# One look-up equality of a product-key expert stage made on ScalarE instead of VectorE

## What was changed

On tiles 0 to 2 the equality of side 0 is made by ScalarE: 16 distances |rank - k| and one rectifier, 1 - distance. It starts when VectorE has written the ranks `first`. The product with `topf` stays on VectorE, behind the next tile's first keys and first six groups of positions. TensorE's identity matmuls of side 0 come later in its program, and `row_numbers` moves behind the first half of the column one-hots. The last tile keeps its order. The two equality buffers change places.

```diff
--- before.py
+++ after.py
@@ -985,7 +985,7 @@
     return last
 
 
-def ranks_of_pairs(nc, then, cand, val, cf, ab, val_ready, most, unit, per_unit):
+def ranks_of_pairs(nc, then, cand, val, cf, ab, val_ready, first_ready, most, unit, per_unit):
 
     TS, STT = nc.vector.tensor_scalar, nc.vector.scalar_tensor_tensor
     ci, cg = cf[:, 6, :].bitcast(U32), cf[:, 7, :].bitcast(U32)
@@ -1017,7 +1017,9 @@
     then(TS(cg, ci, 3, None, ALU.logical_shift_right))
     TS(g1, cg, -1.0, 0.0, ALU.add, ALU.max)
     then(STT(out=own, in0=ci, scalar=float(NP0), in1=ci, op0=ALU.is_lt, op1=ALU.mult))
-    then(STT(out=first, in0=ci_v, scalar=-float(NP0 + NP1 - FK // 2), in1=g1_v, op0=ALU.add, op1=ALU.max))
+    first_of_tile = STT(out=first, in0=ci_v, scalar=-float(NP0 + NP1 - FK // 2), in1=g1_v, op0=ALU.add, op1=ALU.max)
+    first_of_tile.then_inc(first_ready[0], 1)
+    nc.vector.wait_ge(*first_ready)
     then(STT(out=rest_v, in0=first, scalar=-8.0, in1=ci_v, op0=ALU.mult, op1=ALU.add))
     then(STT(out=second, in0=rest_v, scalar=-8.0, in1=own_v, op0=ALU.add, op1=ALU.max))
 
@@ -1634,6 +1636,7 @@
         unit = sb("f_unit", [P, QTILES])
         per_unit = sb("f_per_unit", [P, QTILES])
         minus_row = sb("f_minus_row", [P, P // 4])
+        minus_k = sb("f_minus_k", [P, FK])
         hi = sb("f_hi", [P, P], FP16)
         col = sb("f_col", [P, P], FP16)
         pickT = sb("f_pickT", [P, 2, P], FP16)
@@ -1642,8 +1645,8 @@
         rowhot = sb("f_rowhot", [P, P // PAIR, P, PAIR], FP16)
         colhot = sb("f_colhot", [P, P // PAIR, NC, PAIR], FP16)
 
-        eq1 = bench[:, NC * P:].bitcast(FP16).rearrange("p (j n) -> p j n", j=K)
-        eq = (cf[:, :, :].rearrange("p a n -> p (a n)").bitcast(FP16).rearrange("p (j n) -> p j n", j=K), eq1)
+        eq0 = bench[:, NC * P:].bitcast(FP16).rearrange("p (j n) -> p j n", j=K)
+        eq = (eq0, cf[:, :, :].rearrange("p a n -> p (a n)").bitcast(FP16).rearrange("p (j n) -> p j n", j=K))
         colw = sb("f_colw", [P, 2, P // PAIR, NC, PAIR], FP16)
         gel = room.rearrange("p (c n) -> p c n", n=P)
         wd = bench[:, 0:NC * P].rearrange("p (c n) -> p c n", n=P)
@@ -1661,6 +1664,10 @@
         sim_ready = sem("f_sim_ready")
         sim_copied = sem("f_sim_copied")
         chain = sem("f_chain")
+        first_ready = sem("f_first_ready")
+        minus_k_ready = sem("f_minus_k_ready")
+        first_apart = sem("f_first_apart")
+        first_equal = sem("f_first_equal")
         pick_ready = sem("f_pick_ready")
         pickT_ready = sem("f_pickT_ready")
         pickT_copied = sem("f_pickT_copied")
@@ -1743,11 +1750,13 @@
                     pe.wait_ge(w_copied, t * NW)
                 for n in range(WPARTS):
                     mm = nc.tensor.transpose(ps_p[:, n * P:(n + 1) * P], spart[:, n, :], identb[:, :])
-                for side in (1, 0):
-                    pe.wait_ge(pick_ready, 2 * t + 2 - side)
-                    for j in range(K):
-                        mm = nc.tensor.matmul(ps_k[side], eq[side][:, j, :], identb[:, :], start=(j == 0), stop=(j == K - 1))
-                    mm.then_inc(pickT_ready, 1)
+                picks_of(t, 1)
+
+            def picks_of(t, side):
+                pe.wait_ge(pick_ready, 2 * t + 2 - side)
+                for j in range(K):
+                    mm = nc.tensor.matmul(ps_k[side], eq[side][:, j, :], identb[:, :], start=(j == 0), stop=(j == K - 1))
+                mm.then_inc(pickT_ready, 1)
 
             def weights(t, groups=range(NW)):
                 pe.wait_ge(pickT_copied, 3 * t + 2)
@@ -1794,8 +1803,17 @@
                         if t > 0:
                             result(t - 1, range(before_picks(t)))
                         pick_transposes(t)
+                    if t == 0 and g == picks_after(t) + 2:
+                        picks_of(t, 0)
                 if t + 2 < QTILES:
                     key_scores(t + 2)
+                first_at = before_picks(t)
+                if 0 < t < QTILES - 1:
+
+                    first_at += 6
+                    result(t - 1, range(before_picks(t), first_at))
+                if t > 0:
+                    picks_of(t, 0)
                 if t == QTILES - 1:
                     result(t - 1, range(before_picks(t), BEFORE_WEIGHTS))
                     weights(t, range(BY_COPY))
@@ -1803,7 +1821,7 @@
                     weights(t, range(BY_COPY, NW))
                     continue
                 if t > 0:
-                    result(t - 1, range(before_picks(t), NC))
+                    result(t - 1, range(first_at, NC))
                 weights(t)
             result(QTILES - 1)
 
@@ -1816,6 +1834,20 @@
                     act.wait_ge(sim_used, t - 1)
                 for hf in range(2):
                     nc.scalar.copy(sim[:, hf * FH:(hf + 1) * FH, :].rearrange("p g k -> p (g k)"), ps_s[:, hf, :]).then_inc(sim_copied, 1)
+
+            def first_distances(t, numbers):
+                if 0 in numbers:
+                    act.wait_ge(first_ready, t + 1)
+                if t == 0:
+                    act.wait_ge(minus_k_ready, 1)
+                for k in numbers:
+                    far = nc.scalar.activation(eq[0][:, k, :], ab[:, 0, :], ACT.Abs, bias=minus_k[:, k:k + 1])
+                if K - 1 in numbers:
+                    far.then_inc(first_apart, 1)
+
+            def first_rectified(t):
+                act.wait_ge(first_apart, t + 1)
+                nc.scalar.activation(eq[0], eq[0], ACT.Relu, bias=1.0, scale=-1.0).then_inc(first_equal, 1)
 
             def copy_picks(t):
                 if t > 0:
@@ -1873,13 +1905,19 @@
                                    ps_w[:, g % 2, :].rearrange("p (n c) -> p n c", c=NC)).then_inc(w_copied, 1)
 
             act.wait_ge(tables_in, TABLES * 16)
+            nc.scalar.activation(minus_k[:, :], iota[:, :, 0], ACT.Copy, scale=-1.0).then_inc(minus_k_ready, 1)
             for t in range(QTILES):
                 copy_topf(t)
                 for g in range(NH):
                     gelu(t, g)
                     if g == 0 and t + 1 < QTILES:
                         copy_scores(t + 1)
+                    if 0 < t < QTILES - 1 and g == picks_after(t) - 1:
+                        first_distances(t, range(4))
                     if g == picks_after(t):
+                        if t < QTILES - 1:
+                            first_distances(t, range(4 if t else 0, K))
+                            first_rectified(t)
                         copy_picks(t)
                 if t < QTILES - 1:
                     rows(t)
@@ -1920,10 +1958,13 @@
 
                     dve.wait_ge(pickT_copied, 3 * t)
                 dve.wait_ge(topf_copied, t + 1)
-                for side in (1, 0):
+                for side in (1, 0) if t == QTILES - 1 else (1,):
                     then(TT(eq[side], ab[:, side:side + 1, :].to_broadcast([P, K, FH * K]), iota[:, 0:K, :], ALU.is_equal))
-                    eqr = eq[side].rearrange("p j (k h) -> p j k h", h=FH)
-                    TT(eqr, eqr, topf[:, side, :, :].unsqueeze(2).to_broadcast([P, K, K, FH]), ALU.mult).then_inc(pick_ready, 1)
+                    keys_of_members(side)
+
+            def keys_of_members(side):
+                eqr = eq[side].rearrange("p j (k h) -> p j k h", h=FH)
+                TT(eqr, eqr, topf[:, side, :, :].unsqueeze(2).to_broadcast([P, K, K, FH]), ALU.mult).then_inc(pick_ready, 1)
 
             def by_pair(v, width):
 
@@ -1943,7 +1984,8 @@
 
                 then(TS(hi[:, :], pickT[:, 1, :], float(NC), None, ALU.is_ge))
                 then(STT(out=col[:, :], in0=hi[:, :], scalar=-float(NC), in1=pickT[:, 1, :], op0=ALU.mult, op1=ALU.add))
-                row_numbers(t)
+                if t == QTILES - 1:
+                    row_numbers(t)
 
             def one_hots(t):
                 for half in range(2):
@@ -1952,6 +1994,8 @@
                     shape = [P, P // PAIR // 2, NC, PAIR]
                     TT(colhot[:, pairs, :, :], steps2[:, 0:NC, :].unsqueeze(1).to_broadcast(shape),
                        by_pair(col[:, toks], NC), ALU.is_equal).then_inc(hot_parts, 1)
+                    if t < QTILES - 1 and half == 0:
+                        row_numbers(t)
                     dve.wait_ge(hot_parts, 2 * t + half + 1)
                     for n in range(WPARTS):
                         last = TT(colw[:, n, pairs], colhot[:, pairs, :, :], by_pair(wpart[:, n, toks], NC), ALU.mult)
@@ -1987,11 +2031,13 @@
 
                     then(pair_sums(nc, top, cand), carry=True)
                     then(best_sums(nc, cand, val), carry=True)
-                ranks_of_pairs(nc, then, cand, val, cf, ab, val_ready, most[:, :], unit[:, t:t + 1], per_unit[:, t:t + 1])
+                ranks_of_pairs(nc, then, cand, val, cf, ab, val_ready, (first_ready, t + 1), most[:, :], unit[:, t:t + 1], per_unit[:, t:t + 1])
                 look_up(t)
                 if t + 1 < QTILES:
                     first_keys(t + 1)
```

(2 more changed lines are left out.)

## What the kernel has to compute

```python
inv = jax.lax.rsqrt(jnp.mean(x * x, axis=-1, keepdims=True) + EPS)
x_norm = x * inv * norm_w
q = (x_norm @ wq).reshape(B, T, HEADS, 2, DIM_KEY)          # HEADS 8, DIM_KEY 128
sim = jnp.einsum('bthpd,hkpd->pbthk', q, keys)               # 64 keys a side
s1, i1 = jax.lax.top_k(sim[0], K)                            # K 16
s2, i2 = jax.lax.top_k(sim[1], K)
all_idx = (i1[..., :, None] * NUM_KEYS + i2[..., None, :]).reshape(B, T, HEADS, K * K)
all_scores = (s1[..., :, None] + s2[..., None, :]).reshape(B, T, HEADS, K * K)
final_scores, pk = jax.lax.top_k(all_scores, K)
final_idx = jnp.take_along_axis(all_idx, pk, axis=-1)
wd = expert_down[final_idx]
wu = expert_up[final_idx]
hidden = jnp.einsum('btd,bthkd->bthk', x_norm, wd)
hidden = jax.nn.gelu(hidden, approximate=False)
hidden = hidden * jax.nn.relu(final_scores)
out = jnp.einsum('bthk,bthkd->btd', hidden, wu)
```

## The kernel as it stood

| | |
|---|---|
| Time before, median of 3 | 529.52 us (528.94 to 534.14) |
| The profiled execution | 530.73 us, span of its slowest core 528.9 us |
| Spans of the 8 cores | 522.0 to 528.9 us |
| Granted TensorE clock, mean by core | 0.925 to 0.941 |
| TensorE matmul busy | 486.1 us (92%) |
| VectorE busy | 457.9 us (87%) |
| ScalarE busy | 347.4 us (66%) |
| GpSimd busy | 223.2 us (42%) |

### Its profile

How to read it: one execution, slowest core, us unless ns; L and a number is a source line. 1 busy time by engine, 2 the same in 40 slices (tenths; PEclk the granted TensorE clock), 3 DMA queues, 4 the chain that set the end, 5 groups by cost and what they waited for, 6 DMA issues and landing times. The chain is left out here.

```text
span 528.9 us, 12670 instructions; the slowest of 8 cores (522.0 to 528.9 us)
## 1 busy us (share of the span) xinstructions
PE 486.1 (92%) x4646; PEld 411.1 (78%) x4646; DVE 457.9 (87%) x1590; ACT 347.4 (66%) x607; POOL 223.2 (42%) x266
## 2 busy tenths in 40 slices
PE   7979999999999999999999996992999899498977
PEld 5458888888888888888789785681997898497866
DVE  4868989999999999988988597999999999998950
ACT  1547888888888888888445542249729844954900
POOL 4178777777777777772252000100710710341200
PEclk9999999999999999999998785796799899689969
DMA  7233222222222222165494000000000000000000
GB/s 223 78 84 72 43 41 50 47 46 48 46 47 48 47 47 46 29 210 201 160 335 187 1 1 0 2 2 0 4 0 1 13 2 2 12 1 2 1 12 10
DMA packets 12682, 29.11 MB, mean 55 GB/s; under 512 B 4044, under 2 KB 6348, under 8 KB 11980
## 3 DMA queue, kind: packets, MB, share of 16 engines
q1 hardware_dynamic: 12620, 28.30, 19.3%
HBM read 18.72 MB, written 1.05 MB: 37 GB/s over the span
## 5 line engine op out<-in xcount | busy, mean ns | idle before, releaser
L315 PE MATMUL g_ps<-g_trig_r,b_uv 128*128 128x512 f32 x384 | 112.5, 401 | 0.0
L544 DVE CUSTOM_DVE_ANT_0 b_sx<-g_ps,b_odd 128x512 f32<-128x512 f32 x128 | 83.1, 687 | 14.7 <-ACT b_odd L444 13.4
L577 DVE TENSOR_TENSOR b_pT<-g_ps,b_pT 128x512 f16<-128x512 f32 x128 | 81.7, 680 | 0.8 <-ACT b_pT L455 0.8
L455 ACT CAST b_pT<-g_ps 128x512 f16<-128x512 f32 x128 | 68.8, 589 | 19.2 <-PE g_ps L326 19.2
L315 PEld LDWEIGHTS g_ps<-g_trig_r,b_uv 128*128 128x128 f32 x384 | 67.6, 188 | 11.0
L448 ACT ACTIVATE b_probs<-b_sx,b_nmax 128x1024 f32<-128x1024 f32 x64 | 74.2, 1159 | 1.2 <-DVE b_nmax L548 1.0
L326 PE MATMUL g_ps<-g_ident,b_probs 128*128 128x128 f32 x512 | 68.6, 277 | 0.4 <-DVE b_pT L577 0.3
L2030 POOL TENSOR_TENSOR g_bench<-g_room,g_bench 128x512 f32<-128x512 f32 x24 | 30.1, 1293 | 84.7 <-ACT g_bench L1872 84.7
L1735 PE MATMUL f_ps_h<-g_xrT,g_dn 128*128 128x128 f32 x512 | 60.6, 281 | 0.6 <-ACT g_room L1859 0.6
L1735 PEld LDWEIGHTS f_ps_h<-g_xrT,g_dn 128*128 128x128 f32 x512 | 59.8, 197 | 1.3 <-ACT g_room L1859 0.8
L326 PEld LDWEIGHTS g_ps<-g_ident,b_probs 128*128 128x128 f32 x512 | 54.9, 140 | 1.9 <-ACT b_probs L448 1.7
(11 more groups left out here) (236 smaller groups left out, 945.2 us busy)
## 6 DMA issues: line engine op xcount, KB each, us to landing
g_ks<-g_room SPq DMA_DIRECT2D x64, 64.0 KB, 2.4
g_dn<-in_f_dnT_dram SPq DMA_DIRECT2D x1, 4096.0 KB, 18.6
g_up<-in_f_up_dram SPq DMA_DIRECT2D x1, 4096.0 KB, 30.2
g_qv<-g_km SPq DMA_DIRECT2D x64, 32.0 KB
g_bench<-in_f_wqT_dram SPq DMA_DIRECT2D x1, 2048.0 KB, 9.3
g_room<-in_cross_dram SPq DMA_DIRECT2D x1, 2005.0 KB, 8.7
a_x<-in_x_dram SPq DMA_DIRECT2D x4, 256.0 KB, 5.0
g_qu<-g_xrT SPq DMA_DIRECT2D x32, 32.0 KB, 2.0
```

What stands on the lines that cost most here:

```text
L315: nc.tensor.matmul(ps_s[:, s % 2, w, :], uv[:, u, pu, w, q], trig_r[:, pt, w, :], start=(n == 0), stop=False)
L455: nc.scalar.copy(pT[:, s % RING, 0, 4 * g:4 * g + 4, :], ps_t[:, g, :].rearrange("p (j n) -> p j n", j=4)).then_inc(hi_done, 1)
L544: nc.vector.tensor_tensor_reduce(out=sx[:, s % 2, n * PAIRS:(n + 1) * PAIRS], in0=ps_s[:, s % 2, 0, :], in1=odd[:, s % 2, :], scale=SCALE, ...
L577: nc.vector.tensor_tensor(pT[:, s % RING, 1, keys_of, :], ps_t[:, g, :].rearrange("p (j n) -> p j n", j=4), pT[:, s % RING, 0, keys_of, :] ...
```

## On the chip

The edit cost 2.5% of the run time.

The kernel takes 544.12 us (median of 4 executions, 542.64 to 545.12) against 529.63 us before (528.94 to 534.14). The ratio is 1.0252, with a 95% interval of 1.0198 to 1.0306: 14.5 us slower, where 538.4 us was forecast. The kernel got slower, as forecast, and the loss of tile 0 came out close to the forecast; the size lies outside the range of 533.0 to 542.0, since parts of the loss behind tile 0 had been priced too low or at nothing.

The account below looks back on a forecast made before the run. The prediction took VectorE to bound the expert stage, with only the last tile's end belonging to TensorE. Losses of 4.1 (tile 0), 2.8 (tile 1) and 2 us (tile 2) summed to 8.9 us, giving 538.4 us, range 533.0 to 542.0.

Parts of the forecast that it names:

- the loss of tile 0: Tile 0: VectorE waits 5.2 us for ScalarE's rectifier; column numbers start near 353.9, not 349.8, 4.1 us lost.
- the kind of chain that follows: ScalarE after tile 0's equality: GELUs 4 to 7, row distances, copies and next tile's GELUs slip, the first by about 5 us.
- the term of tile 1: Tile 1: rectifier ends at 402.8, VectorE ready at 398.8; numbers start near 404.1 instead of 397.2, 2.8 us more.
- the row numbers' move behind half of the column work: Row numbers follow half the column work, so ScalarE's rows start later again; estimated 2 us more in tile 2.
- Tile 2 and tile 3: Estimated 2 us more in tile 2; nothing in tile 3, which keeps both equalities on VectorE.
- The strongest way to the other side: ScalarE's results precede VectorE's six positions: 3.5 us less work, end at 526.0 us; faster by over 1% given 0.04.

## Looking back

### Why the prediction was right in its direction and too small in its size

**The main cause.** ScalarE's equality is ready too late for VectorE, and the delay of tile 0 comes back, larger, in tile 1. VectorE, which sets the time up to the last tile, stood idle 4.86 us in tile 0, 8.73 us in tile 1 and 0.43 us in tile 2 before its product with the equality, 14.0 us in all, for 1.2 us of work saved in each tile. By the medians over eight cores its column numbers (the first step behind the product, `f_col`) start 3.5 us late in tile 0 and 9.6 us late in tile 1. With tile 0 alone done as in the kernel before, they start 1.5 us late in tile 1, and the *median core* (the median span of the cores at a mean granted clock of 0.925 or more) went from 538.8 back to 531.0 us: 7.8 of the 13.5 us that the change had put on it.

**The second cause is the order that came with the change, and the two overlap.** With the equality back on VectorE in every tile and only the new order kept, the column numbers of tile 1 started 1.2 us late, but the median core was still 8.7 us behind the kernel before. So the late equality costs 4.8 us that the order alone does not cost, and not 8 or more: without it the wait before tile 1's row numbers (`f_row`, which need side 0's picks, the sums over 16 identity matmuls) grows from 2.4 to 4.5 us, and VectorE has the equalities to do again.

**Right: tile 0.** The forecast said that ScalarE starts the equality only after its fourth GELU, ends it near 352.6 us, and makes VectorE 4.1 us late at the column numbers. Measured, with 0.83 us taken off since the stage starts that much later after the change: the rectifier ended at 353.07 - 0.83 = 352.2 us and VectorE was 354.47 - 349.97 - 0.83 = 3.7 us late. The cost of 16 distances and a rectifier, 6.7 us, was read off the distances and the rectifier that ScalarE already made for its row one-hots, and held.

**Right: the kind of chain that follows.** ScalarE's GELUs, row distances and weight copies slip and reach the next tile. **Wrong: its length, and with it the term of tile 1.** The forecast let ScalarE's chain slip by 5 us and gave tile 1 2.8 us more. The eighth GELU of tile 1 slipped by 400.50 - 391.61 - 0.83 = 8.1 us and tile 1 cost 407.93 - 397.35 - 0.83 - 3.7 = 6.1 us. The missing 3 us came from TensorE in tile 0, whose clock the forecast had not counted: it waits 3.9 us for side 0's product, its granted clock falls from 1.00 to 0.50 (from 2.4 to 1.2 GHz), and the 16 identity matmuls take 1.74 us instead of 1.06 and the last two groups of hidden values 5.94 us instead of 3.8. With 64 matmuls of no use put into the gap the clock stayed at 1.00, the eighth GELU of tile 1 slipped by 4.8 us, the forecast's 5, the column numbers of tile 1 started 2.4 us earlier than in the change, and the median core gained 2.0 us; the slowest core gained 0.7 us, inside its spread. The Trainium skill, TensorE: Matmul & The Clock Gate, section Why this matters for your kernels, says to leave no idle gaps between bursts of matmuls, since they put the clock back to its lower level; the trace agrees, 1.00 before the gap and 0.50 behind it.

**Wrong: the wait before the row numbers was priced at nothing.** The forecast took the row numbers' move behind half of the column work only as a delay for ScalarE. In tile 1 TensorE makes side 0's picks behind `key_scores` (3.65 us) and six result columns (2.75 us), though the product is ready by the end of `key_scores`, and VectorE waits 2.36 us. With the six columns put behind the picks, the wait is gone and the median core gains 2.3 us. In the kernel with the equality back on VectorE and only the change's order kept, 8.7 us behind the kernel before, putting side 0's matmuls back in their old place in tiles 1 and 2 gave back 4.5 us.

**Tile 2 and tile 3.** The forecast gave 2 us to tile 2, for ScalarE's rows starting later, and none to tile 3. VectorE's column numbers there, first of the kernel before and then after:

```profile
443.20 0.29 DVE L1945 SCALAR_TENSOR_TENSOR f_col<-f_hi,f_pickT 128x128 f16<-128x128 f16 x1
...
484.56 0.29 DVE L1945 SCALAR_TENSOR_TENSOR f_col<-f_hi,f_pickT 128x128 f16<-128x128 f16 x1
```

```profile
456.73 0.29 DVE L1986 SCALAR_TENSOR_TENSOR f_col<-f_hi,f_pickT 128x128 f16<-128x128 f16 x1
...
499.33 0.29 DVE L1986 SCALAR_TENSOR_TENSOR f_col<-f_hi,f_pickT 128x128 f16<-128x128 f16 x1
```

They are 456.73 - 443.20 - 0.83 = 12.7 us late in tile 2, 3.0 us more than in tile 1, and 499.33 - 484.56 - 0.83 = 13.9 us in tile 3, 1.2 us more. The first adds up from rows: 2.4 us before the row numbers, 0.4 us before the product, 1.4 us of slower pair sums (VectorE's three additions of key scores, L975 to L978), less 1.2 us of equality. That the forecast's 2 us came near these 3.0 us was luck: the wait before the row numbers and the pair sums, which make it up, were not in it. The second is again the pair sums, 1.3 us. They run into GpSimd's products, which had not been looked at: the three of tile 2 take 2.0 us before and 3.4 us after. The rows show the link, first VectorE's row numbers and GpSimd's products of the kernel before, then GpSimd's products after, where the row numbers start at 412.23:

```profile
397.67 0.29 DVE L1935 SCALAR_TENSOR_TENSOR f_row<-f_hi,f_pickT 128x128 f16<-128x128 f16 x1
...
412.86 9.93 POOL L2030 TENSOR_TENSOR g_bench<-g_room,g_bench 128x512 f32<-128x512 f32 x8 [26.89 <-ACT g_bench L1872]
```

```profile
427.30 10.29 POOL L2076 TENSOR_TENSOR g_bench<-g_room,g_bench 128x512 f32<-128x512 f32 x8 [36.73 <-ACT g_bench L1904]
```

In tile 1 GpSimd's products start 15.1 to 15.2 us behind the row numbers in both kernels, since ScalarE's part of the rows, TensorE's weights and ScalarE's copies follow on these, and last about 10 us; the pair sums start 23.7 us behind the row numbers before (421.37 - 397.67) and 22.1 us after (434.28 - 412.23), so that they fall almost wholly into the products. ScalarE's equality is not behind this: the pair sums of tiles 2 and 3 take 3.4 us also where VectorE makes the equality and only the new order is kept. That the late row numbers are behind it is read from these times; no run put them back alone. VectorE's timeline, first of the kernel before and then after:

```profile
421.37 0.30 DVE L975 TENSOR_TENSOR g_cand<-g_top 128x128 f32<-128x128 f32 x1
421.59 1.68 DVE L976 TENSOR_TENSOR g_cand<-g_top 128x448 f32<-128x448 f32 x1
423.20 0.21 DVE L978 TENSOR_TENSOR g_cand<-g_top 128x64 f32<-128x64 f32 x1
```

```profile
434.28 0.60 DVE L975 TENSOR_TENSOR g_cand<-g_top 128x128 f32<-128x128 f32 x1
434.79 1.69 DVE L976 TENSOR_TENSOR g_cand<-g_top 128x448 f32<-128x448 f32 x1
436.41 1.27 DVE L978 TENSOR_TENSOR g_cand<-g_top 128x64 f32<-128x64 f32 x1
```

**The strongest way to the other side** was that the equality comes in time and 3.5 us of VectorE's work are won. It never came: even with tile 0 as before and the picks placed well, the equality came 2.9 us late in tile 1 on most cores, since the twelve last distances and the rectifier, 5.5 us, stand behind the eighth GELU, and the median core stayed 3.9 us behind the kernel before. And less than 3.5 us was to be had. In the kernel before, VectorE comes to tile 1's column numbers just behind ScalarE's copy of what they need, ScalarE's row first:

```profile
396.29 0.38 ACT L1826 COPY f_wpart<-f_ps_w 128x256 f16<-128x256 f16 x1
```

```profile
397.12 0.19 DVE L1944 TENSOR_SCALAR f_hi<-f_pickT 128x128 f16<-128x128 f16 x1
```

The copy ends at 396.29 + 0.38 = 396.67, and 397.12 - 396.67 = 0.45 us lie between them. The loop of ScalarE's rows and copies, GpSimd's products, the GELUs and TensorE's hidden values sets that copy, and it was nearly as long as VectorE's own work. So of the 2.3 us that two equalities would have spared VectorE by then, only some 0.5 us could have counted, by an estimate from these two rows that no run tries.

**What stays open.** The last 4.2 us of the order (tile 0's late matmuls, the late product, the late row numbers) were not taken apart by runs, and no run moved the distances ahead of the GELUs on ScalarE. That the slower pair sums cost what they last, and that the late row numbers make them slower, is read from the traces, not tried.

### What to carry to other kernels

Work moved to an engine with idle time is ready only when that engine's fixed program reaches it: lay its start and its end beside the moment at which the bottleneck asks for it, before the busy shares are looked at (ScalarE was busy 66% of the span before the change, and its equality still came 4.9 us late in tile 0). Then follow a delay once round the loop, through every engine that waits for it, and ask of each gap in TensorE what clock the next matmuls will get. When a consumer is moved later in a queue, list what stands in front of it there: 6.4 us of other matmuls stood before 16 short ones. And when waits are compared between kernels, compare cores on which the steps before the wait took the same time.

### What the runs showed of the hardware that was not expected

VectorE's additions of two SBUF tensors stretch when GpSimd multiplies at the same time. The same three take 0.27, 0.62 and 0.22 us in tile 1 after the change on core 1, where the first of them starts at 378.10 us, just ahead of GpSimd's row of products (378.17 us; that row takes 10.62 us, not 10.29), and 1.14, 1.70 and 1.27 us in tile 1 before it, with GpSimd in its row of products from 369.61 us on:

```profile
369.61 10.29 POOL L2030 TENSOR_TENSOR g_bench<-g_room,g_bench 128x512 f32<-128x512 f32 x8 [31.02 <-ACT g_bench L1872]
...
373.59 1.14 DVE L975 TENSOR_TENSOR g_cand<-g_top 128x128 f32<-128x128 f32 x1
374.65 1.70 DVE L976 TENSOR_TENSOR g_cand<-g_top 128x448 f32<-128x448 f32 x1
376.27 1.27 DVE L978 TENSOR_TENSOR g_cand<-g_top 128x64 f32<-128x64 f32 x1
```

Even the smallest, 64 elements wide, then takes 1.27 us, about as long as one of GpSimd's products (10.29 / 8 = 1.29 us). So a shift of VectorE against GpSimd by a few us gives or takes up to 3 us a tile: it took 1.4 us in tile 2 and 1.3 us in tile 3. In tile 1 the changed kernel stood at the edge: on three cores the additions came first and the three took 0.9 us in all, on five they took 4.1 us, and the 3 us between them were lost in the wait that followed. The Trainium skill, SBUF — State Buffer, section Who interferes with whom, says that a VectorE instruction with two SBUF inputs contends with a GpSimd instruction that reads SBUF; the traces agree, with the durations above.
